# Attention logits of three graph layers and the eight-head reciprocals, routed through a DRAM scratch instead of TensorE

## What was changed

The folded vectors become the first eight columns of layer A's weight, so that the logits come out of the same product as Wh: 1,032 columns in three parts of 344 instead of 1,024 in two of 512. A_f, A_s and all that served them are gone. The own logits f1 stay in SBUF; the neighbours' f2 are stored to a DRAM scratch, 16 bytes from each partition, and read back as one line broadcast to all partitions. GpSimd adds the two (A_e). In C and E GpSimd copies the logits (four numbers a partition), they make the same trip, and ScalarE reads the line with f1 as its bias. In F the reciprocals are stored in 512 pieces of 16 bytes and come back broadcast to 32 partitions each. Scores that lay in PSUM lie in SBUF. SyncE issues all of these transfers in one list with the loads and stores of x. The lists of all engines are written anew; layer A's projected features have three slots instead of two.

```diff
-C_rstd:5 C_fcopy:4 E_rstd:7 D_rstd:5 E_right:8 E_xb:7 B_lowh.0:3 A_fleft:2 A_fright:2 D_xb:5 C_hb:4 F_fcopy:6 A_rstd:1
-E_rstd3:7 C_low:4 E_fcopy:7 B_lowh.1:3 C_xb:1
+A_e.1:4 E_f:9 C_hb:6 C_low:6 C_xb:5 B_lowh.1:5 E_rstd:8 C_rstd:6 C_f:5 E_right:9 E_xb:8 D_rstd:6 B_lowh.0:4 A_rstd:2
+A_e.0:3 E_rstd3:8 D_xb:6
+SP_ORDER = """
+C_store:5 x_load:10 C_row:5 A_store.1:3 A_row.0:3 F_store:7 A_row.1:3 F_row:7 x_store:9 E_store:8 E_row:8 A_store.0:2
+""".split()
...
+            def A_store(g, p, s):
+                done(sp, "A_whc_f", g)
+                sp.dma_start(A_line[g].rearrange("(m h) -> m h", h=H0), whs[:, g % SLOTS, H0:FC]).then_inc(S[f"A_store{s}"], 16)
+            def A_row(g, p, s):
+                sp.wait_ge(S[f"A_store{s}"], 16 * (p + 1))
+                before(sp, "A_e", g - G + 1)
+                sp.dma_start(A_row_t[:, s, :], wide(A_line[g])).then_inc(S[f"A_row{s}"], 16)
...
+            def F_store(p):
+                done(sp, "F_recip", p)
+                sp.dma_start(F_line[p].rearrange("j (n q) -> n j q", q=G * K), F_rec[:, :, :, :].rearrange("p j g c -> p j (g c)"))\
+                    .then_inc(S["F_store"], 16)
+            def F_row(p):
+                sp.wait_ge(S["F_store"], 16 * (p + 1))
+                before(sp, "F_on", p)
+                at_first(p, sp, other_lows, WIJ)
+                sp.dma_start(F_rT_t[:, :], F_line[p].unsqueeze(1).to_broadcast([HPC, DH, P * G * K]))\
+                    .then_inc(S["F_row"], 16)
...
+            def A_e(g, p, s):
+                pool.wait_ge(S[f"A_row{s}"], 16 * (p + 1))
+                before(pool, "A_pT", g - G + 1)
+                row = A_row_t[:, s, :].rearrange("p (m h) -> p h m", h=H0)
+                own = whs[:, g % SLOTS, 0:H0].unsqueeze(2).to_broadcast([P, H0, P])
+                pool.tensor_tensor(A_l[:, s, :, :], row, own, ALU.add).then_inc(S["A_e"], 1)
...
             def A_leaky(g, p, s):
-                done(act, "A_s", g)
-                act.activation(pA[:, s, :], pA[:, s, :], ACT.Prelu, alpha=SLOPE_L0).then_inc(S["A_leaky"], 1)
+                done(act, "A_e", g)
+                e = A_l[:, s, :, :].rearrange("p h m -> p (h m)")
+                act.activation(e, e, ACT.Prelu, alpha=SLOPE_L0).then_inc(S["A_leaky"], 1)
...
-                        last = act.activation(one, one, ACT.Prelu, bias=own[:, s, :], alpha=slope)
+                        last = act.activation(t[:, s, :], row[:, :, s, 1], ACT.Prelu, bias=own[:, s, :], alpha=slope)
...
-                dve.wait_ge(S["F_rTc"], RT_OPS * (p + 1))
-                dve.tensor_tensor(pF[:, 0, :], pF[:, 0, :], F_rT_t[:, :], ALU.mult).then_inc(S["F_on"], 1)
+                dve.wait_ge(S["F_row"], 16 * (p + 1))
+                o = pF[:, 0, :].rearrange("p (c g n) -> p c g n", c=K, g=G)
+                dve.tensor_tensor(o, o, F_rT_t[:, :].rearrange("p (n g c) -> p c g n", g=G, c=K), ALU.mult).then_inc(S["F_on"], 1)
...
-                split_project(pA[:, 1, :], A_hT, s, wh).then_inc(S["A_wh_hi"], 1)
+                    split_project(bank, A_hT, s, [w[:, :, cols] for w in wh_hl]).then_inc(S["A_wh_" + part], 1)
...
-                pe.matmul(pA[:, s, :], A_left[:, s * P:(s + 1) * P], A_right[:, s, :, :].rearrange("r h m -> r (h m)"),
-                          start=True, stop=True).then_inc(S["A_s"], 1)
...
-                logits_transposed(pC, C_f3).then_inc(S["C_fT"], 1)
...
-                neighbours_logits(pC, C_fT_t).then_inc(S["C_s"], 1)
```

More of the change, by code:

```diff
@@ L24 @@
 PE_ORDER = """
[L25 to L28, removed]
+A_pT.0:2 F_out:6 B_wh0.1:3 A_zT:1 C_ffn:4 D_q:5 B_wh1.1:3 A_pT.1:2 B_wh2.1:3 B_wh3.1:3 F_s:5 A_wh_f.0:1 E_pT:7
@@ L50 @@
-E_rstd3:7 C_low:4 E_fcopy:7 B_lowh.1:3 C_xb:1
+A_e.1:4 E_f:9 C_hb:6 C_low:6 C_xb:5 B_lowh.1:5 E_rstd:8 C_rstd:6 C_f:5 E_right:9 E_xb:8 D_rstd:6 B_lowh.0:4 A_rstd:2
[3 more added lines that the diff above has]
+C_store:5 x_load:10 C_row:5 A_store.1:3 A_row.0:3 F_store:7 A_row.1:3 F_row:7 x_store:9 E_store:8 E_row:8 A_store.0:2
 """.split()
 STEP_SEMAPHORES = """
-A_stats A_moments A_rstd A_z A_zT A_high A_low A_f A_fround A_frest A_fleft A_fright A_wh_hi A_wh_lo
-A_whc_hi A_whc_lo A_s A_leaky A_max A_exp A_recip A_norm A_pT A_attn
+A_stats A_moments A_rstd A_z A_zT A_high A_low A_wh_f A_wh_m A_wh_l
@@ L82, in gnn_stack @@
     F3 = w_l3.shape[1]
-    QUAD = 32
+    FC = 2 * H0
+    THIRD = (FC + HD) // 3
+    assert 3 * THIRD == FC + HD and THIRD > FC + D
     SCALE = float(DH) ** -0.5
@@ L149, in gnn_stack @@
         A_hT = high_low("A_hT", [P, K * W])
-        A_f_t = sb("A_f_t", [P, W], F32R)
-        A_left = sb("A_left", [P, W], F32R)
-        A_right = sb("A_right", [P, G, H0, P], F32R)
+        A_row_t = sb("A_row_t", [P, G, P * H0])
         A_l = probs[:, 0:G * H0 * P].rearrange("p (g h m) -> p g h m", g=G, h=H0)
@@ L180, in gnn_stack @@
         F_pT = sb("F_pT", [P, G, HEADS_L1, P])
-        F_m, F_sum, F_rec = (sb(n, [P, G, HEADS_L1]) for n in ("F_m", "F_sum", "F_rec"))
+        F_m = sb("F_m", [P, G, HEADS_L1])
+        F_sum, F_rec = (sb(n, [P, HPC, G, K]) for n in ("F_sum", "F_rec"))
         wk_w, F_rT_t = sb("wk_w", [P, K, D]), sb("F_rT_t", [P, K * W])
-        F_f3, F_frest_t = sb("F_f3", [P, P], BF16), sb("F_frest_t", [P, G * HEADS_L1])
-        F_fT_t = sb("F_fT_t", [P, P], BF16)
         F_oT = high_low("F_oT", [P, K * W])
@@ L310, in wh_part, with third @@
         def wh_part(t, c):
-            return t[:, c, :, :].rearrange("p h d -> p (h d)")
+            if t is wh_w:
+                return t[:, c, :, :].rearrange("p h d -> p (h d)")
+            return t[:, c, FC:FC + HD]
+        THIRDS = {"f": (slice(0, THIRD), 0, 0), "m": (slice(THIRD, 2 * THIRD), 1, 0), "l": (slice(2 * THIRD, 3 * THIRD), 1, 1)}
+        def third(part, s):
+            cols = THIRDS[part][0]
+            return cols, pA[:, THIRDS[part][1 + s], 0:THIRD]
         def flat(t):
@@ L341, in _ @@
                 sp.dma_start(dst, src).then_inc(weights_loaded, 16)
-            for p in range(2, PAIR_SLOTS):
-                if p == STAGED.start:
-                    sp.wait_ge(wout_lows, 2)
+            for p in range(2, STAGED.start):
                 sp.wait_ge(x_loaded, 16 * p)
                 load(p)
[L347 to L351, removed]
@@ L352, in _, with staged_loads, x_load @@
-            for p in range(PAIRS - PAIR_SLOTS, PAIRS):
-                sp.wait_ge(stored, 16 * p)
-                store(p)
+            def staged_loads():
+                sp.wait_ge(wout_lows, 2)
+                for p in range(STAGED.start, PAIR_SLOTS):
+                    sp.wait_ge(x_loaded, 16 * p)
+                    load(p)
+            def x_load(p):
+                if p + PAIR_SLOTS < PAIRS:
+                    sp.wait_ge(stored, 16 * (p + 1))
+                    sp.wait_ge(x_loaded, 16 * (p + PAIR_SLOTS))
+                    load(p + PAIR_SLOTS)
@@ new lines, in C_store, with C_row, E_store @@
+            def C_store(p):
+                done(sp, "C_f", p)
+                sp.dma_start(C_line[p].rearrange("(m f) -> m f", m=P), C_f_t[:, :, :].rearrange("p g t -> p (g t)"))\
+                    .then_inc(S["C_store"], 16)
+            def C_row(p):
+                sp.wait_ge(S["C_store"], 16 * (p + 1))
+                before(sp, "C_leaky", p)
+                sp.dma_start(C_row_t[:, :], wide(C_line[p])).then_inc(S["C_row"], 16)
+            def E_store(p):
+                done(sp, "E_f", p)
+                sp.dma_start(E_line[p].rearrange("(m f) -> m f", m=P), E_f_t[:, :, :].rearrange("p g t -> p (g t)"))\
+                    .then_inc(S["E_store"], 16)
@@ new lines, in E_row @@
+            def E_row(p):
+                sp.wait_ge(S["E_store"], 16 * (p + 1))
+                before(sp, "E_leaky", p)
+                sp.dma_start(E_row_t[:, :], wide(E_line[p])).then_inc(S["E_row"], 16)
+            def F_store(p):
[8 more added lines that the diff above has]
+                    .then_inc(S["F_row"], 16)
@@ L355, in _ @@
+            rounds(sp, SP_ORDER, {
+                "x_store": store, "x_load": x_load, "A_store.0": A_store[0], "A_store.1": A_store[1],
+                "A_row.0": A_row[0], "A_row.1": A_row[1], "C_store": C_store, "C_row": C_row,
+                "E_store": E_store, "E_row": E_row, "F_store": F_store, "F_row": F_row,
+            }, {("A_store.0", 3): staged_loads})
             sp.wait_ge(stored, 16 * PAIRS)
@@ L373, in _ @@
                                pattern=[[-1, P]], channel_multiplier=1).then_inc(consts_built, 1)
[L374 to L392, removed]
             def wh_low():
@@ L451, in F_fcopy @@
-            def F_fcopy(p):
-                signal, n = S["F_fcopy"], G * HEADS_L1
-                part = [F_f3[:, n * k:n * (k + 1)] for k in range(3)]
-                f, frest = F_rec[:, :, :].rearrange("p g h -> p (g h)"), F_frest_t[:, :]
-                done(pool, "F_recip", p)
-                if p > 0:
-                    pool.wait_ge(S["F_rT"], RT_OPS * (p - 1) + 1)
```

(142 more changed lines are left out.)

213 lines of the change are left out of this document (76 added, 137 removed).

## What the kernel has to compute

```python
x += L0(relu(ln(x)))   # A, B: GAT of 4 heads x 256; C: GAT of one head, FFN, layer norm
x += L1(relu(ln(x)))   # D, F: masked attention, 8 heads x 32
x += L2(relu(ln(x)))   # E: deg*(x@Wi + b) + adj @ (x@Wj)
x += L3(relu(ln(x)))   # E: GAT of one head, 128 features

# the GAT of L0 and L3, per head:
Wh = x @ W;  f1 = Wh @ a[:O];  f2 = Wh @ a[O:]
e  = leaky(f1[n] + f2[m]);  e = where(adj > 0, e, -1e9)
out = softmax(e, over m) @ Wh
```

## Baseline

| | us |
|---|---|
| measured, median of three | 2607.35 |
| span of the profiled execution | 2600.1 |
| TensorE (PE) busy | 2509.9 (97%) |
| VectorE (DVE) busy | 2204.7 (85%) |
| ScalarE (ACT) busy | 2107.7 (81%) |
| GpSimd (POOL) busy | 1307.7 (50%) |
| chain that ended last, share of PE | 92% |
| A_f, its three products (PE) | 41.9, 36.4, 36.2 |
| transposes of the split logits and reciprocals (PE, L1234) | 14.7, 14.1, 14.0 |
| C_s and E_s (PE, L1239) | 17.6, 17.7 |
| A_wh, three products of 512 columns, mean ns of one | 438, 396, 396 |
| B_wh, three products of 258 columns, mean ns of one | 300, 284, 282 |
| A_frest; fT copies; F_rTc (DVE) | 27.4; 12.6, 11.6, 13.8; 44.0 |

### Its profile

How to read it: one execution, slowest core, us unless ns; L and a number is a source line. 1 busy time by engine, 2 the same in 40 slices (tenths; PEclk the granted TensorE clock), 3 DMA queues, 4 the chain that set the end, 5 groups by cost and what they waited for, 6 DMA issues and landing times.

```text
span 2600.1 us, 64265 instructions
## 1 busy us (share of the span) xinstructions
PE 2509.9 (97%) x21569; PEld 2313.4 (89%) x21569; DVE 2204.7 (85%) x8352; ACT 2107.7 (81%) x5836; POOL 1307.7 (50%) x2279
## 2 busy tenths in 40 slices
PE   4899999999999999999999999999999999999985
PEld 3789999999999999999999999999999999999864
DVE  5588888888888888888888888888888888988874
ACT  3788888888888888888888888888888888888853
POOL 4545555555455455455455455555545545545431
PEclk9999999999999999999999999999999999999987
DMA  4000000000000000000000000000000000000000
GB/s 135 1 2 16 12 18 18 10 18 18 10 18 18 10 18 18 10 18 18 9 18 18 14 14 18 17 11 18 18 10 18 18 10 18 18 9 14 9 9 13
DMA packets 41287, 44.29 MB, mean 17 GB/s; under 512 B 2816, under 2 KB 40448, under 8 KB 40832
## 3 DMA queue, kind: packets, MB, share of 16 engines
q1 hardware_dynamic: 40816, 39.14, 4.7%
q10 hardware_dynamic: 144, 1.05, 0.1%
HBM read 23.40 MB, written 16.78 MB: 15 GB/s over the span
## 4 chain that ended last, share of the span: by engine, by line
PE 92%; ACT 2%; DVE 2%; issue 2%; POOL 1%; SPq 1%; DMA 0%; DVEq 0%; ACTq 0%; POOLq 0%
PE pA L1119 15%; PE pB L1226 14%; PE pB L1119 10%; PE pB L1193 9%; PE pE L1119 7%; PE pC L1119 7%; PE pF L1347 4%; PE pF L1119 3%; PE pF L1360 2%; PE pA L1334 2%; PE pE L1110 2%; PE pE L1425 2%; PE pC L1269 2%; PE pA L1186 2%; PE pE L1410 1%
## 5 line engine op out<-in xcount | busy, mean ns | idle before, releaser
L707 ACT ACTIVATE F_s_t<-F_s_t,F_m 128x128 f32<-128x128 f32 x1024 | 318.9, 396 | 0.0
L496 POOL TENSOR_TENSOR C_hid_low<-C_hid_t,C_hid_high 128x512 fp32r<-128x512 f32 x64 | 83.5, 1304 | 452.9 <-ACT C_hid_high L573 452.9
L1226 PE MATMUL pB<-wout_high,B_h_high 128*128 128x258 f32 x1024 | 307.5, 300 | 1.7 <-DVE B_h_low L926 1.0
L1226 PE MATMUL pB<-wout_low,B_h_high 128*128 128x258 f32 x1024 | 290.5, 284 | 0.0
L1226 PE MATMUL pB<-wout_high,B_h_low 128*128 128x258 f32 x1024 | 289.2, 282 | 0.0
L1193 PE MATMUL pB<-probs,whs 128*128 128x128 f32 x2048 | 279.6, 280 | 1.9 <-ACT wh L647 1.1
L1193 PEld LDWEIGHTS pB<-probs,whs 128*128 128x128 f32 x2048 | 251.0, 193 | 3.5 <-issue 3.0
L1119 PE MATMUL pA<-wh_high,A_hT_high 128*128 128x512 f32 x512 | 224.2, 438 | 5.1 <-POOL wh_low L398 5.1
L490 POOL TENSOR_TENSOR B_h_low<-B_e,B_h_high 128x512 fp32r<-128x512 f32 x128 | 164.3, 1284 | 89.0 <-ACT B_h_high L640 89.0
L1226 PEld LDWEIGHTS pB<-wout_high,B_h_high 128*128 128x128 f32 x1024 | 193.8, 189 | 10.3 <-DVE B_h_low L926 1.6
L1119 PE MATMUL pA<-wh_low,A_hT_high 128*128 128x512 f32 x512 | 202.8, 396 | 0.0
(11 more groups left out here) (269 smaller groups left out, 9789.2 us busy)
## 6 DMA issues: line engine op xcount, KB each, us to landing
xs<-in_x SPq DMA_DIRECT2D x64, 256.0 KB, 2.7
out_x<-xs SPq DMA_DIRECT2D x64, 256.0 KB, 2.1
probs<-in_a_heads ACTq DMA_DIRECT2D x1, 1024.0 KB, 5.4
F_pT<-in_w_heads SPq DMA_DIRECT2D x2, 512.0 KB, 7.2
xs<-in_w_out SPq DMA_DIRECT2D x1, 1024.0 KB, 9.8
F_s_t<-in_wijT SPq DMA_DIRECT2D x1, 512.0 KB, 5.8
C_h_t<-in_a_out SPq DMA_DIRECT2D x1, 256.0 KB, 10.0
D_q_t<-in_w SPq DMA_DIRECT2D x1, 256.0 KB, 7.0
```

Source lines behind the costliest of these rows:

```text
L707: last = act.activation(F_s_t[:, s, h, :], F_s_t[:, s, h, :], ACT.Exp, scale=-1.0, bias=F_m[:, s, h:h + 1])
L1226: last = pe.matmul(pB[:, 0, 0:D + 2], a, w[:, k, :], start=(k == 0 and i == 0), stop=(k == KH - 1 and i == 2))
```

## Measured

New time over old: 1.0318, so slower.

The changed kernel takes 2690.13 us (median of four runs, 2684.73 to 2692.79) against 2607.14 (median of four of the kernel before): a ratio of 1.0318, interval 1.0303 to 1.0332. It is 3.2% slower, where 2,480 us was forecast.

What follows compares the result with a forecast made beforehand. TensorE was taken to bound the kernel: 269 us removed and 131 us added make 138 us less, against perhaps 10 us more filling and draining, so 2,480 us from 2607.14, range 2,435 to 2,570.

Steps and rivals of the forecast that it cites:

- TensorE's sum: On TensorE over the execution: 269 us of work removed, 131 us added by layer A's wider projection, net 138 us less.
- the other engines fit: VectorE loses 109 us, ScalarE swaps 25 us for some 23, GpSimd swaps steps; VectorE and ScalarE near 90% busy.
- the forecast's subtraction: On VectorE: instructions that leave its list take away 27 + 38 + 44 = 109 us.
- The rival that the prediction named: SyncE's list: late 16-byte stores hold lines; ScalarE and VectorE stand over 4 us in 64 rounds, about 2,720 us; slower 0.18.
- the 5 us that were assumed: Each DRAM trip, a store and a dependent load: some 5 us, with about ten steps of other work between.
- Filling and draining: At the kernel's start and end: a pipeline about one round deeper adds perhaps 10 us, with TensorE only partly busy.
- a share of 85 to 90% leaves room: VectorE and ScalarE, near 90% busy at 37 us a pair, were taken to keep up with TensorE.

## Looking back

### Why the prediction was wrong

The forecast was 2,480 us, 127 us faster; the kernel became 83 us slower. The main cause is that VectorE's instructions now run beside large GpSimd instructions and wait, while they run, for these to end: 331 us of such stands in the changed kernel, 3 us in the kernel before.

1. TensorE's sum, 138 us less work, was right in its prices and nearly right in its total. The matmuls and transposes that made and spread the logits and the reciprocals left its list, and layer A's projection in 18 matmuls of 344 columns a graph cost 769 us in all against 629.5 for 12 of 512: 140 us more, where 131 had been worked out. TensorE's busy time fell by 82 us in the changed kernel and by 108 us once the stands were taken out.

2. The step that failed is "the other engines fit". It took VectorE's instructions at their old prices, subtracted 109 us for those that leave, and had no term for what GpSimd runs beside them. Instead VectorE's busy time rose from 2204.7 to 2420.8 us. The maximum of layer A's scores (A_max), which now reads them from SBUF, went from 287 to 602 ns on average, the scale of E's layer norm (E_z) from 402 to 767, the division by layer A's softmax sums (A_norm) from 699 to 1152: together 321 us. They are not slower in general: their medians are 280, 406 and 693 ns. Some of their instances stand until a GpSimd instruction beside them has ended (1.37 us beside 1.30, against 0.28 alone). Without its 331 us of stands VectorE would be at 2,090 us (an estimate), close to the 2,096 that the forecast's subtraction gives.

3. That the stands are the main cause of the loss is shown from both sides. With all work and all trips kept, and GpSimd's large steps only moved and made to wait so that they run elsewhere, the kernel took 2514.57 us, 176 us less than the change and 3.5% less than the kernel before; the stands fell to 69 us, and TensorE was busy for 1,039.7 of the 1,040 us of the middle stretch again, where the changed kernel had 979. In the kernel before, moving the scores from PSUM to SBUF alone, with the lists untouched, cost 59 us (2663.39), through one long head of A_max in eight.

4. Two things of the change brought it about. Reading the scores from PSUM had kept A_max out of this contention; in SBUF it is exposed. In the old lists that alone makes 62 of 512 maxima long (71 us more), in the new lists 150 (164 of the 321 us). And the new lists put E_z and A_norm, whose operands the change left alone, beside GpSimd's bias adds and its new addition of the logits, A_e (157 us): E_z waits for a reciprocal root of GpSimd, whose next step is the bias add D_xb, so that in 62 of 64 rounds E_z begins 0.07 us behind D_xb. Making D_xb wait until E_z and the next A_max are done gave 67 us back.

5. The rival that the prediction named, late lines behind 16-byte stores, had the right direction for a wrong reason. A trip of layer A's logits takes about 7.6 us (3.0 for the store, 4.6 for the line), not the 5 us that were assumed, but the lists cover it: without the trips the changed kernel took 2683.80 us, no measurable difference, and the stands stayed. Only with the stands gone do the trips cost 18 us.

6. Smaller misses. The scaling of F's output by the reciprocals (F_on) reads them with a step of 16 bytes and takes 1,088 ns every time instead of 700, 25 us in all. Filling and draining cost more than the 10 us assumed: at 36.7 against 38.6 us a pair, 64 pairs should save 122 us, and the kernel with GpSimd's steps moved apart saves 90, so some 32 us lie outside the steady stretch. By the counts of matmuls some 25 of them (an estimate) lie behind 2,340 us, at the end, where TensorE of that kernel is busy for 98 of 130 us and then for 13 of 45. What holds it there was not tried.

That a share of 85 to 90% leaves room was the wrong reading, too. VectorE's list is in order, and its steps feed ScalarE and TensorE within the round: with the scores in SBUF and the old lists, a stand of 1.1 us once a pair moved the end by 0.9 us a pair, though VectorE was busy for 85% of the span.

### What to carry to other kernels

Before an operand moves from PSUM to SBUF, or a list is reordered, look in the timeline at what GpSimd runs in the same microseconds. In this kernel a VectorE instruction with two SBUF inputs, or a one-input fp32 scale from SBUF to SBUF, that began inside a large two-input GpSimd instruction took what was left of that one and 0.15 to 0.55 us more. A mean that grows while the median stays is the sign of such stands: ask for shortest, median and longest, and compare starts and ends. Making GpSimd wait can make a kernel faster, and here its large steps did not hold VectorE where it reads PSUM.

### What the runs showed of the hardware that was not expected

- The stand ends with the GpSimd instruction: 128x128 maxima of 0.28 us take 1.35 to 1.38 us beside 128x512 adds of 1.30 to 1.32, and all 309 long instances of A_max, E_z and A_norm end 0.14 to 0.16 us (A_norm 0.54 to 0.55) behind a GpSimd instruction. VectorE's maxima with a PSUM source are never held: the longest of all 1,024 in the changed kernel takes 292 ns, though 276 of them lie wholly inside a GpSimd instruction of over 1 us. "SBUF — State Buffer" of the Trainium skill, section "SBUF: two separate sides", states an exclusive lock for exactly these VectorE forms, and the rows agree.
- GpSimd's one-input instructions hold VectorE as well, but not always: beside the one-input D_xb of 0.78 us E_z took 0.87 us instead of 0.41, while 103 of 145 maxima with two SBUF inputs passed beside one-input steps at their usual time. The lock as that page of the Trainium skill states it would hold these too; here the measurement decides, and which instructions take the lock, and when, stays open.
- Stores in 16-byte pieces land after 1.4 to 3.0 us (128 pieces of E's logits after 1.4, of layer A's after 3.0), as against 2.1 us for 256 KB of x in the kernel before, and are cheap in effect: leaving all trips out gained nothing measurable in the changed kernel.
- F_on's step of four words costs 388 ns for 512 elements, 0.76 ns each. The Trainium skill's "Vector Engine (DVE) Microarchitecture Reference", section "Measured stream behaviour on trn2", says that a port streams at its full rate only in runs of two adjacent words or more, and gives 1.73 against 1.05 ns a column for one source that hops by 4 KiB at every element; the difference of 0.68 is near to what was measured here, for a shorter step.
